# Three 256-column products in place of two for n1, and all bias products of n2 and z moved into the head

## The edit

n1's 512-column product (x high and low together with w high) becomes two of 256 columns, and all three products of a block now add into one and the same sum; a half of n1 takes two banks instead of four, those of the fills. ScalarE alone now reads n1's sums (bias and relu into `staged`), then makes the high part, VectorE the low part. The bias rows are loaded ahead of weight unit 1 and split in the head. The two bias products of z run there behind 29 warm-ups, and ScalarE copies them into `rem`, in place of the memset. The four bias products of n2 run between and behind the first fills, in place of 4 warm-ups. The first half of the second "not" row is turned ahead of the second half of the first row.

```diff
-WARM_UPS, MORE_WARM_UPS = 31, 4
+WARM_UPS = 29
-    [Fill(-1, -1, "row", 0, 0), Fill(-1, -1, "row", 0, FB), Fill(-1, -1, "row", 1, 0, blocks=2)]
+    [Fill(-1, -1, "row", 0, 0), Fill(-1, -1, "row", 1, 0, blocks=2), Fill(-1, -1, "row", 0, FB)]
+ROW_BANKS, BANK_HAD = [0, 2, 3, 2, 3], {3: 1, 4: 2}
 # sync
             load(0)
             sp.dma_start(ident[:, :], ident_in).then_inc(ident_in_sem, 16)
+            sp.dma_start(bias_raw, bias_rows).then_inc(bias_in, 16)
             load(1)
...
-                if u == 3:
-                    sp.dma_start(bias_raw, bias_rows).then_inc(bias_in, 16)
 # gpsimd
-            pool.memset(rem[:, :], 0.0).then_inc(cleared, 1)
-            pool.wait_ge(cleared, 1)
+            pool.wait_ge(rem_begun, 2)
 # tensor, turned_products
-                if c and j == 0:
-                    pe.wait_ge(fill_lo, ROW_FILLS)
+                if j == 0:
+                    pe.wait_ge(fill_lo, ROW_FILLS if u else 1)
+                    pe.wait_ge(rem_begun, 2)
...
-                        pe.matmul(out, w[:, 0, :], x, start=j == 0 and d == 0, stop=False)
-                        mm = pe.matmul(out[:, :, 0, :], w[:, 1, :], x[:, :, 0, :], start=False, stop=last)
+                        pe.matmul(out, w[:, 0, :], x[:, :, 0, :], start=first, stop=False)
+                        pe.matmul(out, w[:, 0, :], x[:, :, 1, :], start=False, stop=False)
+                        mm = pe.matmul(out, w[:, 1, :], x[:, :, 0, :], start=False, stop=last)
...
             warm_up(fill_ps[3], WARM_UPS)
+            add_bias(acc_ps[3][:, :], BIAS_ROW["z"] + 1, stop=True).then_inc(bias_sums, 1)
+            add_bias(fill_ps[1][:, :], BIAS_ROW["z"], stop=True).then_inc(bias_sums, 1)
             for n, f in fills_at(-1):
                 if f.slot == 1:
-                    warm_up(fill_ps[3], MORE_WARM_UPS)
+                    for r in range(NOTS):
+                        add_bias(bank(STAGE_NO["n2", 0], r)[:, :], BIAS_ROW["n2"])
                 fill(n, f)
+            add_bias(bank(STAGE_NO["n2", 1], 0)[:, :], BIAS_ROW["n2"] + 1)
+            pe.wait_ge(rem_begun, 1)
+            add_bias(bank(STAGE_NO["n2", 1], 1)[:, :], BIAS_ROW["n2"] + 1)
             for i, (name, c, stage_units) in enumerate(STAGES):
-                if name in BIAS_ROW:
-                    for r in range(SUMS[i]):
-                        add_bias(bank(i, r)[:, :], BIAS_ROW[name] + c)
-                    begun = [True] * SUMS[i]
+                begun = [name == "n2"] * SUMS[i]
 # scalar
-                    ins = act.activation(kept, turned_bank(c, t)[:, :, 1, :], ACT.Identity, bias=ident[:, col:col + 1])
-                ins.then_inc(low_sums, 1)
+                    ins = act.activation(kept[:, cols], bank(i, r)[:, cols], ACT.Relu, bias=ident[:, col:col + 1])
+                ins.then_inc(act_read, 1)
...
             split_w(0)
+            act.wait_ge(bias_in, 16)
+            act.activation(bias_sp[:, 0:COLS], bias_raw[:, 0:COLS], ACT.Copy).then_inc(bias_hi, 1)
             split_w(1)
+            for step, (c, held) in enumerate(((1, acc_ps[3]), (0, fill_ps[1]))):
+                act.wait_ge(bias_sums, step + 1)
+                act.activation(rem[:, c * COLS:(c + 1) * COLS], held[:, :], ACT.Copy).then_inc(rem_begun, 1)
             for n, f in fills_at(-1):
                 fill(n, f)
 # vector
-            def read_turned(u, i, r):
...
-                    ins = dve.tensor_tensor(kept, whole[:, :, 0, :], kept, ALU.add)
-                ins.then_inc(dve_read, 1)
             split_w(0)
+            split_bias()
```

More of the change, by code:

```diff
@@ L75 @@
 BIASES = 4
-BIAS_AT = 1
 LATE_BIAS = {"o1": 0}
@@ L121 @@
 SUM_FILLS = [n for n, f in enumerate(FILLS) if f.kind == "sum"]
+FIELD_FILLS = [n for n, f in enumerate(FILLS) if f.kind == "field"]
 ROW_FILLS = sum(f.kind == "row" for f in FILLS)
-FIELD_FILLS = [n for n, f in enumerate(FILLS) if f.kind == "field"]
+ROW_BANKS, BANK_HAD = [0, 2, 3, 2, 3], {3: 1, 4: 2}
 PLACED = [n for c in range(2) for n in FIELD_FILLS if FILLS[n].k0 == c * FB]
@@ L167, in read_by_act @@
 def read_by_act(stage):
-    return STAGES[stage][0] in ("n2", "t1")
+    return STAGES[stage][0] in TURNED + ("n2", "t1")
 def read_count(stage, result):
@@ L242, in tower @@
         lists_ready, counted = sem("lists_ready"), sem("counted")
-        cleared = sem("cleared")
         row_in = [sem(f"row_in{s}") for s in range(SLOTS)]
@@ L252, in tower, with fill_bank @@
         turned_hi, turned_lo = sem("turned_hi"), sem("turned_lo")
-        low_sums = sem("low_sums")
+        bias_sums, rem_begun = sem("bias_sums"), sem("rem_begun")
         y_cleared, y_ready, y_turned, y_out = sem("y_cleared"), sem("y_ready"), sem("y_turned"), sem("y_out")
         def bank(stage, i):
+            if STAGES[stage][0] in TURNED:
+                return fill_ps[2 * stage + i]
             return acc_ps[2 * (stage % 2) + i]
-        def turned_bank(c, t):
-            return (fill_ps if c else acc_ps)[t][:, :].rearrange("p (f s x) -> p f s x", f=NOTS, s=2)
+        def fill_bank(n):
+            return fill_ps[ROW_BANKS[n] if n < ROW_FILLS else n % 4]
         def wait_read(engine, i, r):
@@ L347, in fill @@
             def fill(n, f):
-                ps = fill_ps[n % 4]
-                if n >= 4:
+                ps = fill_bank(n)
+                if n in BANK_HAD:
+                    pe.wait_ge(fill_lo, BANK_HAD[n] + 1)
+                elif n >= ROW_FILLS:
                     pe.wait_ge(fill_lo, n - 3)
@@ L369, in fill, with add_bias @@
                 t.then_inc(fill_done, 1)
-            def add_bias(ps, row):
+            def add_bias(ps, row, stop=False):
                 pe.wait_ge(bias_split, 1)
-                pe.matmul(ps, bias_sp[:, COLS + row * P:COLS + (row + 1) * P], bias_sp[:, 0:COLS], start=True, stop=False)
+                return pe.matmul(ps, bias_sp[:, COLS + row * P:COLS + (row + 1) * P], bias_sp[:, 0:COLS], start=True,
+                                 stop=stop)
             def warm_up(ps, times):
@@ L381, in turned_products @@
             def turned_products(i, j, unit):
-                u, c = FIRST_UNIT[i] + j, STAGES[i][1]
+                u = FIRST_UNIT[i] + j
                 s0, s1 = unit.slots
-                if c and j == 0:
-                    pe.wait_ge(fill_lo, ROW_FILLS)
+                if j == 0:
+                    pe.wait_ge(fill_lo, ROW_FILLS if u else 1)
+                    pe.wait_ge(rem_begun, 2)
                 for d in range(unit.chunks):
@@ L390, in turned_products @@
                     x = X[:, s0:s1 + 1:s1 - s0, k, :, :]
-                    opening = u == 0 and d == 0
                     for t in range(FB):
@@ L396, in turned_products @@
                             if t == 0 and n is not None:
-                                pe.wait_ge(fill_hi if opening else fill_lo, n + 1)
-                        out = turned_bank(c, t)
+                                pe.wait_ge(fill_hi if u == 0 and d == 0 else fill_lo, n + 1)
+                        out = bank(i, t // 2)[:, t % 2 * 2 * P:(t % 2 + 1) * 2 * P]
                         w = wsp[:, u % SPLIT, :, d * COLS + t * P:d * COLS + (t + 1) * P]
-                        if opening:
-                            pe.matmul(out[:, :, 0, :], w[:, 0, :], x[:, :, 0, :], start=True, stop=False)
-                            pe.matmul(out[:, :, 0, :], w[:, 1, :], x[:, :, 0, :], start=False, stop=False)
+                        first = j == 0 and d == 0 and t % 2 == 0
+                        last = j == len(STAGES[i][2]) - 1 and d == unit.chunks - 1 and t % 2 == 1
+                        if u == 0 and d == 0:
+                            pe.matmul(out, w[:, 0, :], x[:, :, 0, :], start=first, stop=False)
+                            pe.matmul(out, w[:, 1, :], x[:, :, 0, :], start=False, stop=False)
                             continue
-                        last = j == len(STAGES[i][2]) - 1 and d == unit.chunks - 1
-                        pe.matmul(out, w[:, 0, :], x, start=j == 0 and d == 0, stop=False)
-                        mm = pe.matmul(out[:, :, 0, :], w[:, 1, :], x[:, :, 0, :], start=False, stop=last)
+                        pe.matmul(out, w[:, 0, :], x[:, :, 0, :], start=first, stop=False)
+                        pe.matmul(out, w[:, 0, :], x[:, :, 1, :], start=False, stop=False)
+                        mm = pe.matmul(out, w[:, 1, :], x[:, :, 0, :], start=False, stop=last)
                         if d == unit.chunks - 1 and t == FB - 1:
@@ L413, in turned_products, with first_low_products @@
                                 fill(n, f)
-                    if opening:
-                        first_low_products(x)
-            def first_low_products(x):
+                    if u == 0 and d == 0:
+                        first_low_products(i, x)
+            def first_low_products(i, x):
                 pe.wait_ge(fill_lo, 1 + max(filled_by(slot, 0, 0, 0) for slot in range(NOTS)))
@@ L422, in first_low_products @@
                         fill(n, f)
```

(54 more changed lines are left out.)

## The computation

```python
x_not = take(field_vectors, [2, 3], axis=1)            # 8 gathered table rows of 1024 per sample
t = tanh(relu(x_not @ Wn1 + bn1) @ Wn2 + bn2)
iv = field_vectors.at[:, [2, 3], :].set(t)
def pair_fuse(pairs, W1, b1, W2, b2):
    v = concatenate([take(iv, pairs[:, 0], axis=1), take(iv, pairs[:, 1], axis=1)], axis=-1)
    return relu(v @ W1 + b1) @ W2 + b2
and_out = pair_fuse([[0, 1], [2, 3]], Wa1, ba1, Wa2, ba2)
or_out = pair_fuse([[4, 5]], Wo1, bo1, Wo2, bo2)
z = (and_out.sum(axis=1) + or_out.sum(axis=1) + unprocessed fields of iv) / count
h = maximum(concatenate([z, dense_ctx], axis=1) @ W_top1 + b_top1, 0.0)
h = maximum(h @ W_top2 + b_top2, 0.0)
y = h @ W_top3
```

## The kernel as it stood

| what | value |
|---|---|
| measured time, median of 3 | 170.25 us (170.23 to 170.93) |
| profiled execution, its own time | 169.6 us |
| its span on the slowest core | 167.8 us (all cores 167.0 to 167.8), granted clock 1.00 on all |
| PE busy | 162.4 us (97%) |
| DVE busy | 123.5 us (74%) |
| ACT busy | 97.7 us (58%) |
| PE share of the chain that ended last | 97% |
| ACT copy of a fill, high part (L523) | 22 times, mean 568 ns |
| DVE low part of a fill (L705) | 19 times, mean 661 ns |

### Profiler output for the unedited kernel

The page is one execution under the profiler, slowest core; times in us unless marked ns, Lnnn a source line. Parts: engine busy times, 40 slices in busy tenths (PEclk is TensorE's granted clock), DMA queues, the critical chain, the costliest instruction groups (busy, mean ns, idle before and its releaser), DMA issues.

```text
span 167.8 us, 2242 instructions; the slowest of 8 cores (167.0 to 167.8 us)
## 1 busy us (share of the span) xinstructions
PE 162.4 (97%) x806; PEld 136.1 (81%) x806; DVE 123.5 (74%) x171; ACT 97.7 (58%) x117; POOL 26.8 (16%) x21
## 2 busy tenths in 40 slices
PE   6998999999999999999999999999999999999983
PEld 5887888888888888888888888888888888888982
DVE  4534789958389847857668999785687798999721
ACT  3242877719564564555576978664334597778430
POOL 2500386000404020030223407000000000000000
DMA  5999999999999999999754799999998669992000
GB/s 112 256 284 260 300 329 324 325 328 323 337 350 287 238 348 250 267 307 188 267 150 133 226 293 308 272 353 323 320 345 299 192 186 307 292 304 98 2 0 0
DMA packets 13009, 42.30 MB, mean 252 GB/s; under 512 B 2607, under 2 KB 2735, under 8 KB 12998
## 3 DMA queue, kind: packets, MB, share of 16 engines
q1 hardware_dynamic: 10694, 37.96, 71.4%
q0 software_dynamic: 2304, 4.20, 10.3%
HBM read 46.34 MB, written 0.00 MB: 276 GB/s over the span
## 4 chain that ended last, share of the span: by engine, by line
PE 97%; DVE 1%; ACT 0%; issue 0%; DVEq 0%
PE acc_ps L490 23%; PE acc_ps L492 23%; PE acc_ps L491 23%; PE fill_ps L379 6%; PE fill_ps L368 6%; PE fill_ps L407 4%; PE acc_ps L407 4%; PE fill_ps L408 2%; PE acc_ps L408 2%; PE acc_ps L374 1%; PE acc_ps L484 1%; PE acc_ps L403 0%; DVE X L804 0%; PE acc_ps L404 0%; PE acc_ps L423 0%
## 5 line engine op out<-in xcount | busy, mean ns | idle before, releaser
L688 DVE TENSOR_TENSOR wsp<-wraw,wsp 128x1024 fp32r<-128x1024 f32 x69 | 83.1, 1223 | 22.8 <-ACT wsp L508 18.9
L508 ACT ACTIVATE wsp<-wraw 128x1024 fp32r<-128x1024 f32 x69 | 72.3, 1058 | 34.0 <-PE acc_ps L492 23.8
L490 PE MATMUL acc_ps<-wsp,X 128*128 128x512 f32 (+1 forms) x178 | 69.4, 390 | 0.0
L492 PE MATMUL acc_ps<-wsp,X 128*128 128x512 f32 (+1 forms) x178 | 67.7, 380 | 0.0
L491 PE MATMUL acc_ps<-wsp,X 128*128 128x512 f32 (+1 forms) x178 | 67.5, 379 | 0.0
L492 PEld LDWEIGHTS acc_ps<-wsp,X 128*128 128x128 f32 x178 | 33.5, 188 | 6.4
L491 PEld LDWEIGHTS acc_ps<-wsp,X 128*128 128x128 f32 x178 | 33.6, 189 | 5.8
L490 PEld LDWEIGHTS acc_ps<-wsp,X 128*128 128x128 f32 x178 | 33.5, 188 | 5.8
L319 POOL DMA_INDIRECT rem<-tables,lists x8 | 15.6, 1948 | 60.8 <-DMA rem<-tables,lists 46.4
L523 ACT ACTIVATE X<-fill_ps 128x512 fp32r<-128x512 f32 (+1 forms) x22 | 12.4, 568 | 18.1 <-PE fill_ps L368 18.1
L705 DVE TENSOR_TENSOR X<-fill_ps,X 128x512 fp32r<-128x512 f32 (+1 forms) x19 | 12.5, 661 | 7.2 <-ACT X L523 6.8
(11 more groups left out here) (82 smaller groups left out, 77.5 us busy)
## 6 DMA issues: line engine op xcount, KB each, us to landing
wraw<-units SPq DMA_DIRECT2D x69, 512.0 KB, 7.6
late<-late_bias SPq DMA_DIRECT2D x1, 640.0 KB, 9.0
and_bias<-and_bias_row SPq DMA_DIRECT2D x1, 512.0 KB, 9.4
pair<-dense SPq DMA_DIRECT2D x1, 324.0 KB
staged<-bias_rows SPq DMA_DIRECT2D x1, 141.1 KB
rows<-tables,lists POOLq DMA_INDIRECT x8, 11.3
rem<-tables,lists POOLq DMA_INDIRECT x8, 8.4
ident<-ident_in SPq DMA_DIRECT2D x1, 68.0 KB, 5.1
```

The lines of the kernel that those rows point to most:

```text
L490: pe.matmul(ps, xhi, whi, start=not begun[r], stop=False)
L492: mm = pe.matmul(ps, xhi, wlo, start=False, stop=end)
L508: act.activation(wsp[:, u % SPLIT, 0, :], wraw[:, u % RAW, :], ACT.Copy).then_inc(w_hi, 1)
L688: dve.tensor_tensor(wsp[:, u % SPLIT, 1, :], wraw[:, u % RAW, :], wsp[:, u % SPLIT, 0, :].bitcast(f32), ALU.subtract).then_inc(w_split, 1)
```

## Forecast, written ahead of the run

The prediction took TensorE to bound the kernel wherever the change acts, at 97% of the chain of waits. It summed 170.25 - 1.41 - 0.15 + 0.1 = 168.8 us, with a range of 168.2 to 169.9.

## On the chip

The edit saved 0.52% of the run time.

The changed kernel takes 169.46 us (median of 11, 168.73 to 170.31) beside 170.29 us for the kernel before. The ratio is 0.9948, with a 95% interval of 0.9928 to 0.9967: faster by 0.8 us in the medians and by 0.6 to 1.2 us by the interval. Ratios, intervals and mean spans in this document leave out the executions that took over 1.5% longer than the fastest of their kernel or had one die slower at a lower granted clock. The profiled execution took 169.07 us, with a span of 167.3 us on the slowest core, core 1 (166.3 to 167.3 us over the cores, granted clock 1.00 on all).

The account below looks back on a forecast made before the run.

Parts of the forecast that it names:

- Six products give back 1.41 us, at 0.235 each: Starts of the halves of n2 and z: removing six 70x512 bias products gives back 1.41 us on TensorE's chain.
- n1's pace costs 0.1 us: In n1: three 256-column products take 0.355 us against 0.354 a pair before, costing 0.1 us over 60 blocks.
- The head gets shorter by 0.15 us: Ahead of n1: n1 waits for the first fill's low part and starts about 13.5, gaining 0.15 us.
- The earlier bias load lies off the path if the rows still land in time: In the head: loading the bias earlier was taken to lie off the path, provided the rows still land in time.
- The second row turned sooner helps: In the head: the row that n1 waits for is turned earlier; counted within n1's earlier start, a gain of 0.15 us.
- The strongest way to the other side: Head: TensorE held up over a microsecond; n1: 180 narrow products 5 ns slower each; time then 170.6 us.

## Review

### Why the prediction had the direction right and the size too large

The forecast was 168.8 us, a gain of 1.45; measured were 169.46 us, 0.8 to 0.9 us less than before. The main cause of the gain is the six bias products of 70x512 that left the starts of n2's and z's halves. With them alone left out of the kernel before, it took 168.80 us instead of 170.20 in the medians, and from the end of n1 to t2's last products every core needed 125.4 us instead of 126.9, just as in the changed kernel. What took back the rest are a slower n1 and a later start of it; the time ahead of n1's first product is called the head below.

- **Six products give back 1.41 us, at 0.235 each.** Right: 1.47 us between the two marks in the traces, 1.40 us in the medians of the time. No wait took its place there.
- **n1's pace costs 0.1 us.** The step failed in size. The prediction took 0.118 us from six products at the opening of n1 and read 0.355 for three. Sustained, the products of 256 columns start every 0.120 us, so 0.360 a block, and n1 goes from 23.36 us to 23.68. With this part alone put into the kernel before, n1 took 23.74 us and the time rose by 0.27%, or 0.46 us (0.27 to 0.65). A pair of 512 and 256 columns took 0.354, so the product of 512 takes some 0.234, and the two of 256 that replace it 0.240. In the Trainium skill, "TensorE: Matmul & The Clock Gate", section "Back-to-back issue gap", the spacing of a stream of weight loads and products is said to be set by both; the trace agrees, at 0.120 us for every width-256 product that brings its own load. By that page's formulas a load of 128 columns is an estimated 107 ns and a product of 256 columns 109 ns. The profile has 192 ns for such a load, beside the product before it, and 120 ns from start to start, and these measurements decide.
- **The head gets shorter by 0.15 us.** The step failed in its sign. The prediction counted TensorE's and ScalarE's work, took it that the rows and the bias would be there, and had n1 wait for the low part of the first fill. On the slowest core of the profile TensorE waited 0.93 us for the split bias and 0.51 for the first row, its weight load 0.54 for the second, and n1 began at 14.35 us instead of 13.5. It followed TensorE's own turns and bias products behind the second row; on seven of eight cores the profile shows no wait right before it. Over many executions on one chip the mean core span fell by 0.93 us; 1.47 less 0.32 for n1 would be 1.15, so the head costs some 0.2 us on the mean core, an estimate. The slowest core's span fell by 0.7 only, so there it costs some 0.45.
- **The earlier bias load lies off the path if the rows still land in time.** The condition did not hold. Moved ahead alone, in the kernel before, the load cost 0.21%, or 0.36 us (0.17 to 0.54), and 0.23 us of mean core span. The gathered rows took 6.7 and 7.0 us from issue to landing in two profiles of the changed kernel, on the mean of the cores, and 6.0 us when the load was taken out of it. The Trainium skill, "DMA: Bandwidth & Descriptors", section "Queues, rings and completion order", has each DMA engine take turns between the queue rows that it has work for; no run here shows single packets.
- **The second row turned sooner helps.** No gain was found: turned back, the mean core span was 167.26 us beside 167.21.
- **The strongest way to the other side** named both losses, a head held up by over a microsecond and narrow products 5 ns slower each. Both came in a smaller size, at 0.2 to 0.45 us and about 2 ns.

The metric is the slowest of eight cores, and that matters for the head. On one chip the slowest core's span scattered by 0.2 us (standard deviation of 21 executions) in the kernel before and by 0.7 us (11 executions) in the changed one. Landings scatter under the old head too: 31 warm-ups and the turns covered most of them, yet one core waited 0.78 us for the first row there. In the changed kernel more of the head hangs on three landings (weight unit 0, first row, second row), each a little different on every core. That this makes the larger scatter is argued from these waits and not shown apart.

One way is seen in a trace. In a profiled execution of the changed kernel that took 171.31 us, one core waited 0.78 us for the split bias and 0.95 us for the first row. TensorE's granted clock then stood at 0.50, the 1.2 GHz level, from 13 to 16 us, and n1 began there at 16.53 us. Five of 23 executions with the changed head on that chip, in either order of the turns, had one core with a mean clock of 0.99 and a span of 169.4 us or more, as that one; of the kernel before it was one of 22. Only this one of the five was traced. The old head is not free of it: with the six bias products left out of the kernel before, on another chip, one of seven executions had such a core.

On the mean core the loss of the head goes with the load. With the load left out of the changed kernel the mean core span was 1.18 us below the kernel before, where 1.47 less 0.36 for n1 gives 1.11: that head costs nothing, within the scatter of 0.1 us. With the load the gain is 0.93. The two were timed in different jobs, each beside its kernel before. How the slowest core's loss splits between the load, the bias split behind weight unit 0 and ScalarE's two copies stays open: without the load the time moved by 0.3 us, inside overlapping intervals, and n1 still began at 14.62 us on its slowest core, which waited 0.55 us for the split bias and 1.03 for the second row.

### What to carry to other kernels

Work moved from a stage that one engine bounds into a head gained its full length in the stage here, but in the head it must be costed by what it waits for: each transfer that it needs, and everything that stands before it in the in-order queues that prepare it. Where the metric is the slowest of many cores, count the largest of eight landings and not one core's; filler work that waits for nothing hides a part of their scatter, and useful work that waits does not. On one core TensorE's granted clock also fell behind such waits. Take the pace of a product from a sustained stretch of the same shape, not from a handful at an opening: 2 ns on 180 products were over 0.3 us here.

### What was not expected of the hardware

The warm-ups do not run at one pace, and where it changes differs from core to core. The timelines of the changed kernel, cores 6 and then 3, over the same 22 warm-ups of 512 columns:

```profile
4.75 5.20 PE L380 MATMUL fill_ps<-X 128*128 128x512 f32 x22
```

```profile
4.75 6.58 PE L380 MATMUL fill_ps<-X 128*128 128x512 f32 x22
```

The first core is at the later pace of about 0.23 us from start to start almost at once, the other runs the first of them at 0.43, and its warm-ups end 1.4 us later, though the granted clock of the profile is 1.00 (the 2.4 GHz level) for both. So even a head that only TensorE bounds can end at a different time on each core.

The pair of 512 and 256 columns in n1 of the kernel before came at two paces too, 0.346 us a block on cores 0 to 3 and 0.354 on 4 to 7 of one execution, with the clock at 1.00 on all. Blocks of three products of 256 columns took 0.360 us, or 0.120 a product, on every core: n1 took 23.66 to 23.76 us in all five profiles that have them. No run tells why.
